# A macaron block (FFN, attention, FFN): expert products with the weights stationary, normalization on ScalarE, the last shared group behind the experts

### Which function is being tuned?

```python
x = x + 0.5 * ffn(layernorm(x))
x = x + attention(layernorm(x))      # qkv + bias, softmax(q k / sqrt(128)) v, times Wo, + bo
x = x + 0.5 * ffn(layernorm(x))

def ffn(xt):
    scores = softmax(xt @ router_w + router_b) + router_bias      # 16 experts in 4 groups
    # the 2 best groups by their best score, then the 2 best experts in them; gate = their scores
    for w1, b1, w2, b2, w3, b3, ge in experts:                    # 512 -> 128 -> 512
        h = silu(xt @ w1 + b1) * (xt @ w2 + b2)
        y += ge[:, None] * (h @ w3 + b3)
    z = silu(xt @ sw1 + sb1) * (xt @ sw2 + sb2) @ sw3 + sb3       # shared, 512 -> 256 -> 512
    return y + z
```

### What was edited?

It changes five things.

- Expert blocks: gate and up become two products with the weights stationary and 128 token columns moving, so that h comes out transposed; the transposition of h is dropped. The expert bias no longer goes through a matmul for each block: for all blocks at once it is put into a small tile, and enters as the bias of ScalarE's Silu and as the scalar of VectorE's product. ScalarE makes h's high part.
- The first FFN's normalization moves from VectorE to ScalarE, with a shift that VectorE computes for each group.
- The one-hot comparisons read the counting row and the entry numbers from PSUM.
- The attention's value bias goes through Wo once and into the output bias, in place of 16 bias matmuls; the combination stands behind that addition.
- The first FFN's last shared group moves behind the expert blocks on TensorE, ScalarE and GpSimd.

```diff
-        BEFORE = [G, G - 1]
+        BEFORE = [G - 1, G - 1]
...
+                if n == 6:
+                    sp.wait_ge(zadd_s, NT)
...
-            for g in range(G):
+            for g in TURN[0][:BEFORE[0]]:
                 shared_part(0, g)
             experts(0)
-            pool.wait_ge(bo_in_s, 16)
+            for g in TURN[0][BEFORE[0]:]:
+                shared_part(0, g)
+            pool.wait_ge(bva_s, 1)
...
+            def normalize(g, i):
+
+                j = LN_AT["f0", g, i]
+                if i == 0:
+                    act.wait_ge(shift_s, g + 1)
...
+                nc.scalar.activation(xn_slots[XN_AT[j]], x[:, g * GT + i, :], ACT.Identity, bias=shift[:, g, i:i + 1],
+                                     scale=rstd[:, g, i:i + 1]).then_inc(xn_s, 1)
...
-                act.wait_ge(egu_s, l * NB + b + 1)
-                nc.scalar.activation(e_silu[:, s, :], bank[3 + s][:, 0:FI], ACT.Silu, scale=1.0 / WS).then_inc(esilu_s, 1)
+                act.wait_ge(eg_s, l * NB + b + 1)
...
+                nc.scalar.activation(e_silu[:, s, :], gate_bank(b)[:, 0:P], ACT.Silu, bias=hb[:, 0, b:b + 1],
+                                     scale=1.0 / WS).then_inc(esilu_s, 1)
+
+            def block_h_high(l, b):
+
+                act.wait_ge(eh_s, l * NB + b + 1)
+                if b >= HSLOTS:
+                    act.wait_ge(ed_s, l * NB + b - HSLOTS + 1)
+                nc.scalar.activation(e_hT[b % HSLOTS][:, 0, :], up_bank(b)[:, P:2 * P], ACT.Copy).then_inc(ehhi_s, 1)
...
-            def block_gate_up(l, b, e):
...
-                pe.matmul(o, eoh[:, b:b + 1].to_broadcast([P, P]), b12[:, :], start=True, stop=False)
-                weights = lambda c, v: w12p[:, c, bass.ds(e * (4 * FI) + v * 2 * FI, 2 * FI)]
+            def block_in(l, b, e, n):
+
+                r = b % AHEAD
+                o = (gate_bank(b) if n == 0 else up_bank(b))[:, 0:P]
+                weights = lambda c, v: w12p[:, c, bass.ds(e * (4 * FI) + v * 2 * FI + n * FI, FI)]
...
                 for c in range(KC):
-                    pe.matmul(o, xgT[:, r, c, 0, :], weights(c, 0), start=False, stop=False)
-                    pe.matmul(o, xgT[:, r, c, 0, :], weights(c, 1), start=False, stop=False)
-                pe.wait_ge(glo_s, l * NB + b + 1)
+                    pe.matmul(o, weights(c, 0), xgT[:, r, c, 0, :], start=(c == 0), stop=False)
+                    pe.matmul(o, weights(c, 1), xgT[:, r, c, 0, :], start=False, stop=False)
+                if n == 0:
+                    pe.wait_ge(glo_s, l * NB + b + 1)
                 for c in range(KC):
-                    ins = pe.matmul(o, xgT[:, r, c, 1, :], weights(c, 0), start=False, stop=(c == KC - 1))
-                ins.then_inc(egu_s, 1)
-
-            def block_h_T(l, b):
...
+                    ins = pe.matmul(o, weights(c, 0), xgT[:, r, c, 1, :], start=False, stop=(c == KC - 1))
+                ins.then_inc([eg_s, eu_s][n], 1)
...
-                ids = experts_of(0, 4)
+                block_biases(l)
+                ids = experts_of(0, 2)
                 for b in range(NB + 2):
                     if b < NB:
-                        block_gate_up(l, b, ids[b])
-                    if b % 4 == 2 and b + 2 < NB:
-                        ids += experts_of(b + 2, min(4, NB - b - 2))
+                        block_in(l, b, ids[b], 0)
+                    if b >= 2:
+                        block_down(l, b - 2, ids[b - 2])
+                    if b + 2 < NB:
+                        ids += experts_of(b + 2, 1)
+                    if b < NB:
+                        block_in(l, b, ids[b], 1)
                     if b + AHEAD - 1 < NB:
                         block_T(l, b + AHEAD - 1)
...
-            shared_part(0, 3, between=table)
+            table(0)
             experts(0)
+            shared_part(0, 3)
+            pe.wait_ge(attw_s, 32)
+            pe.wait_ge(shact_s, G * 2 * SF)
+            pe.wait_ge(zc_s, NT)
+            pe.matmul(bank[2][:, :], keep[:, C_BQKV + 2:C_BQKV + 3].to_broadcast([P, P]), wo, start=True, stop=True).then_inc(bv_s, 1)
...
+                count, entry = bank[1][:, 256:256 + P], bank[1][:, 384:384 + NK]
+                ve.tensor_copy(count, cnt16[:, :])
+                settle(ve.tensor_copy(entry, kc(C_TK, NK)))
...
-                    ve.tensor_tensor(ohr[:, half, :], cnt16[:, :].unsqueeze(1).to_broadcast([P, NT, P]),
+                    ve.tensor_tensor(ohr[:, half, :], count.unsqueeze(1).to_broadcast([P, NT, P]),
                                      r_h[:, half].unsqueeze(2).to_broadcast([P, NT, P]), ALU.is_equal)
...
+                ve.scalar_tensor_tensor(out=o[:, P:2 * P], in0=o[:, 0:P], scalar=hb[:, 1, b:b + 1], in1=e_silu[:, b % 2, :],
+                                        op0=ALU.add, op1=ALU.mult).then_inc(eh_s, 1)
...
             experts(0)
+            ve.wait_ge(bo_in_s, 16)
+            ve.wait_ge(bv_s, 1)
+            ve.tensor_tensor(bo[:, :], bank[2][:, :], bo[:, :], ALU.add).then_inc(bva_s, 1)
             for i in range(GT):
                 combine(0, i)
                 tile_stats("a", 0, i)
...
-            settle(bias_parts(b12[:, :], S_B12, 2 * FI, C_MASK, (1792, 1920)))
```

More of the change, by code:

```diff
@@ L77, in macaron_kernel @@
         x = sb("x", [P, NT, D])
-        b12 = sb("b12", [P, 2 * FI], BF16)
+        eb12 = sb("eb12", [E, 2 * FI])
+        eohf = sb("eohf", [E, NBP])
         b3 = sb("b3", [P, D], BF16)
@@ L82, in macaron_kernel @@
         sel_sb3 = sb("sel_sb3", [P, P], BF16)
-        sel_bv = sb("sel_bv", [P, P], BF16)
         eoh = sb("eoh", [P, NBP], BF16)
@@ L93, in macaron_kernel @@
         rstd = sb("rstd", [P, 3 * G, GT])
+        shift = veps[:, 0:G, :]
         mhalf = sb("mhalf", [P, GT])
@@ L98, in macaron_kernel @@
         s16 = sb("s16", [P, 16 * 6])
+        hb = s16[:, :].rearrange("p (n b) -> p n b", n=2)
         xn = sb("xn", [P, 2, D])
@@ L148, in macaron_kernel @@
         e_silu = ex1[:, 1536:1792].rearrange("p (s n) -> p s n", s=2)
-        e_h = ex1[:, 1792:2048].rearrange("p (s n) -> p s n", s=2)
-        e_hT = work[:, 5632:5888].bitcast(F16).rearrange("p (s v n) -> p s v n", s=2, v=2)
+        gate_bank, up_bank = (lambda b: bank[3 - b % 2]), (lambda b: bank[4 + b % 2])
+        HSLOTS = 4
+        e_hT = [a.bitcast(F16)[:, n * 2 * P:(n + 1) * 2 * P].rearrange("p (v n) -> p v n", v=2)
+                for a in (work[:, 5632:5888], ex1[:, 1792:2048]) for n in range(2)]
         xn_slots = [xn[:, n, :] for n in range(2)] + [work[:, 2048 + n * D:2048 + (n + 1) * D] for n in range(6)]
@@ L172, in macaron_kernel @@
         var_s = sem("variance_ready")
-        rstd_s = sem("rstd_ready")
+        rstd_s, shift_s = sem("rstd_ready"), sem("shift_ready")
         xn_s = sem("xn_ready")
@@ L198, in macaron_kernel @@
         gT_s, gTc_s = sem("block_transposed"), sem("block_transposed_copied")
-        egu_s, esilu_s, eh_s = sem("block_gate_up"), sem("block_silu"), sem("block_h")
-        ehT_s, ehTc_s = sem("block_h_transposed"), sem("block_h_transposed_copied")
+        eg_s, eu_s, esilu_s, eh_s = sem("block_gate"), sem("block_up"), sem("block_silu"), sem("block_h")
+        ehlo_s = sem("block_h_low_parts")
+        eb_s, hbp_s, hb_s = sem("expert_bias_loaded"), sem("block_bias_done"), sem("block_bias_copied")
+        bv_s, bva_s = sem("value_bias_projected"), sem("value_bias_added")
         ed_s, yo_s = sem("block_down"), sem("block_out_ready")
@@ L292, in macaron_kernel @@
         yin = [a.rearrange("p (k n) -> p k n", k=TOPK) for a in places]
-        YIN_AT = [0, 1, 2, 3, 6, 7, 4, 5] + [0, 1, 6, 7] * 2 + [2, 6, 7, 8, 9, 10, 11, 12] * 2
+        YIN_AT = [2, 12, 6, 7, 6, 7, 0, 1] + [0, 1, 6, 7] * 2 + [2, 6, 7, 8, 9, 10, 11, 12] * 2
         yin_s = [sem(f"results_loaded{n}") for n in range(len(yin))]
@@ L322, in _ @@
             sp.dma_start(bo[:, :], bo_in).then_inc(bo_in_s, 16)
+            sp.dma_start(eb12[:, :], once_in[0:E, S_B12:S_B12 + 2 * FI]).then_inc(eb_s, 16)
             for g in range(2, G):
@@ L473, in _ @@
             last_rows = [[("f1", 3, 0)], [("f1", 3, 1), ("f1", 3, 2)], [("f1", 3, 3)], []]
+            def normalize(g, i):
+                j = LN_AT["f0", g, i]
+                if i == 0:
+                    act.wait_ge(shift_s, g + 1)
+                if slot_before(j):
+                    act.wait_ge(tr_s, TR_AT[LN_TILE[slot_before(j)[-1]]] + 1)
+                    act.wait_ge(xn_out[XN_AT[j]], 16 * stores_from(XN_AT[j], range(j)))
+                nc.scalar.activation(xn_slots[XN_AT[j]], x[:, g * GT + i, :], ACT.Identity, bias=shift[:, g, i:i + 1],
+                                     scale=rstd[:, g, i:i + 1]).then_inc(xn_s, 1)
             def shared_part(l, g, beside_gate_up=(), beside_down=(), beside=None, between=None):
@@ L479, in spread @@
                 def spread(q):
-                    if l == 0:
+                    if l == 0 and g < G - 1:
```

(120 more changed lines are left out.)

18 lines of the change are left out of this document (4 added, 14 removed).

### Where does the old version spend its time?

How to read it: one execution, slowest core, us unless ns; L and a number is a source line. 1 busy time by engine, 2 the same in 40 slices (tenths; PEclk the granted TensorE clock), 3 DMA queues, 4 the chain that set the end, 5 groups by cost and what they waited for, 6 DMA issues and landing times.

```text
span 672.6 us, 11100 instructions
## 1 busy us (share of the span) xinstructions
PE 552.5 (82%) x3678; PEld 368.9 (55%) x3716; DVE 487.7 (73%) x1009; ACT 230.5 (34%) x457; POOL 329.7 (49%) x296
## 2 busy tenths in 40 slices
PE   1485877849999999809879999989959999999970
PEld 1243333428777777504648566544347777777520
DVE  3888799976777777659887663749847777777588
ACT  1335765243333333103515343453323333333130
POOL 0363354765777776403140303054667677775360
PEclk9988998969999999957999999999979999999985
DMA  8875700044444521083200100110026454520099
GB/s 324 314 290 186 296 1 1 0 156 132 163 157 147 188 95 33 2 308 98 95 32 32 50 14 17 63 48 1 0 68 199 139 165 158 168 96 17 10 382 357
DMA packets 35554, 84.15 MB, mean 125 GB/s; under 512 B 8618, under 2 KB 8746, under 8 KB 34352
## 3 DMA queue, kind: packets, MB, share of 16 engines
q0 software_dynamic: 15040, 33.60, 15.3%
q1 hardware_dynamic: 13408, 37.13, 15.0%
q10 hardware_dynamic: 7056, 12.74, 5.0%
HBM read 61.92 MB, written 37.22 MB: 147 GB/s over the span
## 4 chain that ended last, share of the span: by engine, by line
PE 56%; DVE 27%; issue 6%; ACT 4%; DMA 3%; POOL 3%; ACTq 0%; another core or an unknown queue 0%; DVEq 0%; SPq 0%; POOLq 0%
PE bank L641 13%; PE bank L871 6%; PE bank L872 6%; PE bank L875 6%; PE bank L852 6%; DVE x L963 4%; DVE x L961 4%; DVE w L980 3%; DVE st L989 3%; PE bank L771 2%; PE bank L813 2%; PE bank L890 2%; PE bank L805 2%; PE bank L650 2%; PE bank L868 2%
## 5 line engine op out<-in xcount | busy, mean ns | idle before, releaser
L382 POOL DMA_INDIRECT y_d<-xT,sidx x94 | 95.3, 1014 | 58.5 <-DVE xT L1232 52.9
L376 POOL DMA_INDIRECT work<-xn_d,gidx x94 | 99.4, 1058 | 39.0 <-issue 25.7
L871 PE MATMUL bank<-w,xT 128*128 x376 | 89.1, 277 | 0.0
L872 PE MATMUL bank<-w,xT 128*128 x376 | 89.0, 276 | 0.0
L351 POOL TENSOR_TENSOR rstd<-veps,mhalf 128x4 f32<-128x4 f32 x12 | 13.5, 1121 | 144.8 <-DVE veps L998 144.8
L569 ACT ACTIVATE xT<-bank 128x128 f32<-128x128 f32 x94 | 26.1, 278 | 169.9 <-PE bank L875 169.9
L1211 DVE TENSOR_TENSOR xT<-xT,bank 128x128 f32<-128x128 f32 x94 | 27.0, 287 | 76.5 <-ACT xT L569 76.5
L641 PE MATMUL bank<-xT,sw 128*128 128x512 f16 x336 | 78.7, 393 | 4.4 <-ACT shared L494 2.2
L641 PE MATMUL bank<-w,work 128*128 x282 | 76.2, 379 | 1.6
L1223 DVE TENSOR_TENSOR xT<-bank,xT 128x512 f16<-128x512 f32 x94 | 63.8, 679 | 5.5 <-ACT xT L575 5.5
L852 PE MATMUL bank<-keep,work 128*128 128x128 f32 x376 | 58.5, 279 | 10.7 <-DMA work<-xn_d,gidx 10.7
(11 more groups left out here) (181 smaller groups left out, 1102.8 us busy)
## 6 DMA issues: line engine op xcount, KB each, us to landing
xT<-y_d SPq DMA_DIRECT2D x16, 512.0 KB, 7.4
w<-w_in SPq DMA_DIRECT2D x7, 1024.0 KB, 6.4
xn_d<-xn ACTq DMA_DIRECT2D x20, 256.0 KB, 2.0
work<-y_d SPq DMA_DIRECT2D x10, 512.0 KB, 7.5
x<-x_in SPq DMA_DIRECT2D x4, 1024.0 KB, 12.9
out<-x ACTq DMA_DIRECT2D x16, 256.0 KB, 5.6
w<-w_in SPq DMA_DIRECT2D x1, 3584.0 KB, 11.6
xn_d<-work ACTq DMA_DIRECT2D x12, 256.0 KB, 2.2
```

The source lines that it names most:

```text
L376: pool.indirect_dma_start(xg[:, s, :], None, xn_d[l][:, :], bass.IndirectOffsetOnAxis(ap=gidx[:, b:b + 1], axis=0), bounds_check=last_toke ...
L382: pool.indirect_dma_start(y_d[l][:, :], bass.IndirectOffsetOnAxis(ap=sidx[:, b:b + 1], axis=0), yo[:, s, :], None, bounds_check=last_resul ...
L871: pe.matmul(o, xgT[:, r, c, 0, :], weights(c, 0), start=False, stop=False)
L872: pe.matmul(o, xgT[:, r, c, 0, :], weights(c, 1), start=False, stop=False)
```

### How long did it take before?

| what | value |
|---|---|
| time, median of 3 runs | 675.87 us (675.8 to 677.84) |
| profiled execution | 674.91 us, span 672.6 us |
| PE busy | 552.5 us (82%) x3678 |
| PEld (weight loads, beside PE) | 368.9 us (55%) x3716 |
| DVE busy | 487.7 us (73%) x1009 |
| ACT busy | 230.5 us (34%) x457 |
| POOL busy | 329.7 us (49%) x296 |
| granted TensorE clock, mean | 0.939 |
| chain that ended last | PE 56%, DVE 27%, issue 6%, ACT 4%, DMA 3%, POOL 3% |

### Did it help?

Change in run time: +6.4%.

The changed kernel takes 720.19 us (median; 718.74 to 721.25), the kernel before 676.6 us beside it: a ratio of 1.064, with a 95% interval from 1.061 to 1.067. It is 44 us slower.

The account below looks back on a forecast made before the run. It took TensorE's matmul occupancy to bound the expert blocks and VectorE, nearly always busy, the stretch before them. 675.9 - 17 - 13 + 12 - 1 = 657; it predicted 656 us, 642 to 670.

Parts of the forecast that it names:

- a sum of four terms: Whole kernel: 675.9 - 17 (blocks) - 13 (ahead of them) + 12 (moved shared group) - 1 (attention's bias matmuls) = 657 us.
- The blocks: Two runs of 47 expert blocks: 24 short matmuls replace about 1.53 us of work per block; 94 blocks fall about 17 us.
- Twenty-four cost 1.33 to 1.37 us, so a block falls by 0.16 to 0.20 us: Expert blocks: 24 matmuls of 128 columns, each with its weight load, replace about 1.53 us of a block.
- the price of a short matmul, 57 ns: Router's counting pass: 15 short matmuls in 1.01 us, less 0.16 us for the last record, give 57 ns each.
- The prediction's price of the array itself: Expert blocks: TensorE never rests, so a block costs what its matmuls occupy; 94 blocks fall by about 17 us.
- The strongest way to slower: Expert blocks: short matmuls take 98 ns each, a block grows 0.8 us, kernel near 750 us; chance of slower 0.10.
- The stretch ahead of the blocks: Up to the first block: VectorE, nearly always busy, loses about 20 us of work; 13 us counted as gained.
- about 20 us: VectorE before the first block: work lost through 16 normalizations, the expert bias splitting and part of the one-hots.
- The group behind the blocks: First combination waits for the value-bias matmul behind the whole moved shared group, near 19 us; adds about 12 us.
- The attention's bias matmuls: Attention: its bias matmuls were to save 1 us.

### Why was the prediction wrong?

The prediction was 656 us, faster; the kernel takes 720. It was a sum of four terms, and the largest of them has the wrong sign.

**The blocks: -17 us forecast, +38 us measured. This is the main cause.** The step that failed is "Twenty-four cost 1.33 to 1.37 us, so a block falls by 0.16 to 0.20 us". It counted what the matmuls occupy on the array, and put at nothing what they need in TensorE's instruction stream, which carries out register operations, semaphore waits and register loads itself and hands the matmuls on to the array. It took the price of a short matmul, 57 ns, from the router's counting pass, which has constant addresses. In the expert blocks the address of the weights depends on the expert, and the instruction stream forms each new address with a register operation of its own. Two such operations start 0.125 us apart.

In the kernel before, eight of the twelve 256-column matmuls of a block needed one (the other four reuse an address), and each matmul occupies the array for 0.11 us: the stream needed about 2.0 us for a block of 2.83 us and stayed hidden. The change halved the columns of the matmuls and doubled their number, so that sixteen matmuls of 0.055 us on the array need 0.125 us each in the stream. With 18 register operations (two are for the down product), three semaphore waits at the same pace and a register load of 0.56 us for every single block, the stream needs 3.25 us, and a block went from 2.83 to about 3.3 us. Of the 1.2 us that the stream gained, eight more register operations make 1.0 and the load for every block, in place of every fourth, 0.35; one wait fewer takes off 0.125.

Two runs show it from both sides. With gate and up at constant weight addresses (the choice of the expert left out there) and the same number and size of matmuls a block took 2.65 us and the kernel 670.4 us, 50 us less. With the old form of the blocks put back and the rest of the change kept, the kernel took 683.4 us, 37 us less. With the expert numbers read four at a time it took 703.9 us, 16 us less, and the blocks without a load 2.67 to 2.81 us. So it is the sum that costs: the register operations and waits (2.63 us) fill a block about as far as the array does (2.65 us), and the load of each block comes on top.

The prediction's price of the array itself was right: with constant addresses the two runs of blocks took 128.1 and 128.2 us, against 136.3 and 135.1 before, 15 us less where 17 were forecast. But in the changed kernel the array no longer set the pace. The sign could have been read from the kernel before: its records by line show a 46 ns register operation for eight of a block's twelve gate and up matmuls and loads of 1.00 us, and its trace shows the operations 0.125 us apart.

The Trainium skill's page "Advanced Engine Details and Errata", section "Sequencer Loop", says that a sequencer pushes engine instructions into a queue and executes control instructions itself. The trace agrees: the matmuls behind the transpositions, for which the stream had run ahead, stand 0.055 us apart, and those behind a register load 0.125.

The Trainium skill's page "TensorE: Matmul & The Clock Gate", section "Back-to-back issue gap", gives about 81 ns for a 128-column matmul in a stream of weight loads and matmuls. By that figure 24 of them would take 1.94 us (an estimate), and a block would be close to the measured one, but for another reason; the runs do not bear it out, since with constant addresses such pairs stood 55 ns apart.

**The strongest way to slower that the prediction named: 750 us, if each short matmul takes "the 98 ns that a weight load's record shows".** The direction came true and the mechanism did not. Weight loads of 95 to 98 ns overlap: with constant addresses one started every 0.055 us.

**The stretch ahead of the blocks: -13 us forecast, -8.1 measured.** The first expert number was loaded at 139.4 us and not at 147.5. VectorE did lose the work that was counted, the normalizations, the bias splitting and a part of the comparisons: it was busy for 121.6 us up to that load before and for 100.4 us after, where "about 20 us" less were forecast. But only a small part of it shortened the stretch. With the last shared group put back ahead of the blocks the first number was loaded at 144.05 us, so 4.6 of the 8.1 us come from the moved group, which the forecast did not name here, and 3.5 from all the rest. Part of the lost work became waiting: VectorE's wait for ScalarE's copies of transposed tiles rose from 7.6 to 17.6 us, on the engine that had taken over the normalizations. That ScalarE's new work is what delayed those copies is a reading of the trace and was not tried alone.

**The group behind the blocks: +12 us forecast, +13.7 measured.** The first combination waited for the 10.4 us of gate and up, the GpSimd products, the down matmuls and the value-bias matmul, as forecast. With the group put back ahead of the blocks the kernel took 711.7 us: 13.2 us less behind the blocks, 4.6 us more ahead of them. So the move alone costs 8.5 us.

**The attention's bias matmuls: -1 us forecast, no gain seen** (the stretch that holds them went from 207.4 to 207.8 us).

The sum of the measured terms is -8.1 + 38.2 + 13.7 + 0.3 + 1.0, or 45 us, the difference of the two spans.

### What carries over to other kernels?

A matmul with an address from a register costs two things: columns on the array and a register operation in the engine's instruction stream. Here the second is 0.125 us, so in a row of matmuls that all need a new address one under some 300 columns at 2.4 GHz (an estimate: 0.125 us against 0.11 us for 256) gains nothing from getting shorter. Add up the instructions that the stream carries out itself (register operations, semaphore waits, register loads) for one turn of the loop, as one adds up an engine's busy time; a busy share of 99% of overlapping matmul records does not show that the array is the limit.

Work that is moved into an idle stretch of one engine has a cost where its result is waited for: look what stands behind it in each engine's order before moving it.

### What was not expected of the hardware?

- A register operation of TensorE's stream is recorded with 46 ns and a semaphore wait with 51 ns, but in the changed kernel's blocks each starts about 0.125 us after the one before it, also when nothing is waited for.
- The load of one expert number took 0.30 us with constant addresses and 0.54 us (median) in the changed kernel; four numbers took 1.00 us in the kernel before and 1.29 us with the new blocks. In the changed kernel it took about 0.30 us too in several of the first blocks of a run and in the last ones, and mostly 0.5 to 0.6 between; why stays open.
- The one-hot comparison of 2048 float16 elements took 3.30 us with its counting row in SBUF and 2.29 us with a float32 copy of it in PSUM; of 768 elements 1.96 and 0.95 us. The trace points to GpSimd and not to PSUM as the cause. In the kernel before, the product behind the comparison, with both operands in SBUF, took 0.96 us where no GpSimd operation was under way when it started, and 1.90 us where one was (timeline of VectorE and GpSimd):

```profile
128.11 1.59 POOL L358 TENSOR_TENSOR shared<-shared 128x512 f32<-128x512 f32 x1 [0.35 <-ACT shared L500]
128.62 1.90 DVE L1182 TENSOR_TENSOR work<-work,keep 128x768 f16<-128x768 f16 x1
...
476.48 0.96 DVE L1182 TENSOR_TENSOR work<-work,keep 128x768 f16<-128x768 f16 x1
477.10 1.46 POOL L358 TENSOR_TENSOR shared<-shared 128x512 f32<-128x512 f32 x1 [1.47 <-ACT shared L500]
```

  All eight comparisons before started beside a GpSimd operation under way, which ended 1.1 to 1.2 us later, and were about 1 us longer than those after. Those after, with one operand in PSUM, took the same time beside GpSimd (2.29 us at 496.48) as without it (2.29 us at 112.14). No run had the comparison in SBUF with GpSimd at rest.
